# Moving the ordering of routing weights, the table loads and the last groups of a fused graph and mixture-of-experts kernel

**Trace summary.** How to read it: one execution, slowest core, us unless ns; L and a number is a source line. 1 busy time by engine, 2 the same in 40 slices (tenths; PEclk the granted TensorE clock), 3 DMA queues, 4 the chain that set the end, 5 groups by cost and what they waited for, 6 DMA issues and landing times.

```text
span 2450.6 us, 46313 instructions
## 1 busy us (share of the span) xinstructions
PE 2231.4 (91%) x12337; PEld 1895.0 (77%) x12338; DVE 1788.4 (73%) x4960; ACT 1298.3 (53%) x1898; POOL 1413.5 (58%) x1508
## 2 busy tenths in 40 slices
PE   3999999999999999995888888886869999999997
PEld 2888888888888888874777777776758878888885
DVE  8666666666666666635888888887757888888775
ACT  3223232232232232226777777776547777777775
POOL 5555555555555545533555555554457777777885
PEclk9999999999999999997999999998979999999998
DMA  5444544555555656646787778788644688777640
GB/s 197 129 146 126 154 150 132 161 141 153 168 147 161 170 153 162 166 110 195 238 242 239 240 237 236 245 249 264 184 106 92 135 172 174 154 170 164 126 89 5
DMA packets 189493, 409.54 MB, mean 167 GB/s; under 512 B 74874, under 2 KB 92734, under 8 KB 189386
## 3 DMA queue, kind: packets, MB, share of 16 engines
q0 software_dynamic: 83248, 206.89, 35.1%
q1 hardware_dynamic: 106202, 202.19, 26.1%
HBM read 252.97 MB, written 228.91 MB: 197 GB/s over the span
## 4 chain that ended last, share of the span: by engine, by line
PE 59%; DVE 12%; issue 11%; DMA 8%; POOL 6%; ACT 2%; DVEq 1%; POOLq 1%; SPq 0%; ACTq 0%
PE hp L1555 36%; PE agg L1573 6%; PE pu L1714 5%; DMA rows_t<-normed,tok_T 4%; PE tp L1703 3%; PE pu L1715 3%; DVE x L1248 2%; POOL counted L691 2%; DVE z_t L1286 1%; DVE glu_e L1516 1%; DVE xnT_lo L1273 1%; DMA where_t<-where 1%; PE dp L1740 1%; PE tg L1741 1%; PE tg L1740 1%
## 5 line engine op out<-in xcount | busy, mean ns | idle before, releaser
L1555 PE MATMUL hp<-w_hi,aggT_hi 128*128 128x512 f32 x1264 | 403.4, 400 | 0.0
L1555 PE MATMUL hp<-w_lo,aggT_hi 128*128 128x512 f32 x1264 | 397.4, 395 | 0.0
L1555 PE MATMUL hp<-w_hi,aggT_lo 128*128 128x512 f32 x1264 | 397.1, 395 | 0.0
L1555 PEld LDWEIGHTS hp<-w_hi,aggT_lo 128*128 128x128 f32 x1264 | 237.2, 188 | 58.1
L1555 PEld LDWEIGHTS hp<-w_lo,aggT_hi 128*128 128x128 f32 x1264 | 237.1, 188 | 57.5
L1555 PEld LDWEIGHTS hp<-w_hi,aggT_hi 128*128 128x128 f32 x1264 | 231.7, 188 | 50.8
L837 POOL DMA_INDIRECT out<-sum_t,tok_T x105 | 167.3, 1593 | 110.0 <-DVE sum_t L1472 82.6
L887 ACT ACTIVATE x_e<-dst_rows,affine 128x1024 f32<-128x1024 f32 x79 | 98.3, 1245 | 245.2 <-DVE affine L1176 245.2
L660 POOL DMA_INDIRECT acc_t<-acc,where_t x79 | 82.9, 1050 | 234.9 <-DVE minus_mean L1257 169.2
L563 POOL DMA_INDIRECT src_rows<-in_x,edge_idx x79 | 96.5, 1222 | 198.2 <-DMA src_keys<-in_keys 185.5
L590 POOL DMA_INDIRECT where<-edge_no_two,first_idx_two x79 | 81.8, 1035 | 215.9 <-DVE first_idx_two L1170 206.9
(11 more groups left out here) (237 smaller groups left out, 6310.6 us busy)
## 6 DMA issues: line engine op xcount, KB each, us to landing
acc<-result SPq DMA_DIRECT2D x79, 520.0 KB, 5.1
x_in<-in_x SPq DMA_DIRECT2D x79, 512.0 KB, 4.8
normed<-xn SPq DMA_DIRECT2D x78, 512.0 KB
out<-z_t SPq DMA_DIRECT2D x78, 512.0 KB
up_raw<-in_up SPq DMA_DIRECT2D x18, 287.0 KB, 5.2
src_keys<-in_keys SPq DMA_DIRECT2D x79, 64.0 KB, 2.9
w_raw<-in_w SPq DMA_DIRECT2D x8, 512.0 KB, 9.2
first<-down_d SPq DMA_DIRECT2D x1, 4096.0 KB, 16.9
```

Of the source, the lines that this page charges most:

```text
L1555: mm = pe.matmul(out_ap[:, c0:c1], left, right[:, c0:c1], start=s, stop=e)
```

**Timings so far.**

| what | value |
| --- | --- |
| time, median of 3 runs | 2466.28 us (2463.96 to 2466.32) |
| the profiled execution's own time | 2452.41 us |
| its span in the trace | 2450.6 us |
| TensorE busy | 2231.4 us (91%) |
| VectorE busy | 1788.4 us (73%) |
| GpSimd busy | 1413.5 us (58%) |
| ScalarE busy | 1298.3 us (53%) |
| edge stage, about | 0 to 1087 us |
| routing stage, about | 1087 to 1770 us |
| expert stage, about | 1796 us to the end |
| 1500 to 1700 us: VectorE, TensorE busy | 174.77 us, 173.15 us |
| GpSimd idle ahead of its gather, three and four steps after the group's count began | 3.49 us, 3.35 us |
| `minus_mean` of VectorE in the step after a count | starts at 1655.95 us, lasts 0.15 us |
| landing of `acc_t<-acc,where_t`, median of 79 | 5.6 us |
| landing of `listed<-tok,place_idx`, median of 76 | 5.0 us |

**Computes.**

```python
# N = E = 10000, D = 1024, hidden 64, 8 routed and 2 shared experts, top 2
h = layernorm(x) @ W
e = exp(-leaky_relu((h @ a_l)[src] + (h @ a_r)[dst], 0.1))
h_prime = segment_sum(e[:, None] * h[dst], src) / (segment_sum(e, src)[:, None] + 1e-5)
x = x + elu(h_prime)
y = layernorm(x)
weights, indices = top_k(softmax(y @ gate_w + gate_b), 2)
def swiglu(i, w1, b1, w2, b2, w3, b3):
    return (silu(y @ w1[i] + b1[i]) * (y @ w2[i] + b2[i])) @ w3[i] + b3[i]
shared = mean over the 2 shared experts of swiglu
routed = sum over the 2 chosen experts of weight * swiglu
x = x + shared + routed
```

**Modification.**

- GpSimd orders the weights of a group at step 6 of the group, behind its second list write, and no longer at step 4 behind the count; SyncE's store of `chosen` moves with it. The last two groups are handled apart.
- The `second` table is loaded from ScalarE's queue inside the last steps of the routing stage (one part at step 75, the rest at step 77), and no longer from SyncE's queue after its last steps. `xn` and `xnT_hi` are placed earlier in memory, so that `second` covers them and no longer the shared tables.
- The last two groups have places and tokens in buffers of their own; the last group is picked, classified and put in the list ahead of the last tile's gated unit and down product, and so are the counts and the table of tiles.
- SyncE loads the shared tables at step -3 of the routing stage, no longer ahead of its first step.
- The last expert tile's down product goes into the banks `tp` and `pu`, and does not wait for the sums of the tile before it.

```diff
@@ -190,14 +190,14 @@
                 acc_t = tile(route, "acc_t", [P, 2, ROW])
                 x_in = tile(route, "x_in", [P, 2, D])
                 exp_y = tile(route, "exp_y", [P, D])
+                xn = tile(route, "xn", [P, 2, D])
+                down_b_raw = xn[0:KB, 1, :]
+                xnT_hi = tile(route, "xnT_hi", [P, 2, KD, P], f32r)
                 shared_hi = tile(route, "shared_hi", [P, D], f32r)
                 shared_lo = tile(route, "shared_lo", [P, D], f32r)
                 down_b = tile(route, "down_b", [P, D], f32r)
                 z_t = tile(route, "z_t", [P, 2, D])
                 x1 = tile(route, "x1", [P, 4, D])
-                xn = tile(route, "xn", [P, 2, D])
-                down_b_raw = xn[0:KB, 1, :]
-                xnT_hi = tile(route, "xnT_hi", [P, 2, KD, P], f32r)
                 xnT_lo = tile(route, "xnT_lo", [P, 2, KD, P], f32r)
                 up_b = tile(route, "up_b", [P, 2, P + NE], f32r)
                 up_b_raw = x1[0:KB, 0, 0:2 * (P + NE)].rearrange("p (w n) -> p w n", w=2)
@@ -231,8 +231,8 @@
                 place_idx = tile(route, "place_idx", [P, GROUP], i32)
                 place_i = tile(route, "place_i", [P, 3, GROUP], i32)
                 tok = tile(route, "tok", [P, GROUP], i32)
-                last_places = tile(route, "last_places", [P, GROUP], i32)
-                last_tok = tile(route, "last_tok", [P, GROUP], i32)
+                last_places = tile(route, "last_places", [P, 2, GROUP], i32)
+                last_tok = tile(route, "last_tok", [P, 2, GROUP], i32)
                 two_classes = tile(route, "two_classes", [P, 2, NC])
                 over = tile(route, "over", [P, CAP])
                 tiles_of = tile(route, "tiles_of", [P, 1])
@@ -331,9 +331,23 @@
 
             return in_group(g) < GROUP
 
+        def at_end(g):
+
+            return isinstance(g, int) and g >= GROUPS - 2
+
         def places_of(g):
 
-            return last_places if is_last(g) else place_idx
+            return last_places[:, g - (GROUPS - 2), :] if at_end(g) else place_idx
+
+        def is_final(j, c):
+
+            return isinstance(j, int) and j * 4 + c == BT - 1
+
+        def outputs_of(j, c):
+
+            if is_final(j, c):
+                return tp[:, :], pu[:, :, :].rearrange("p u n -> p (u n)")
+            return dp[:, :], tg[:, :]
 
         def wait(eng, semaphore, value):
 
@@ -491,7 +505,9 @@
                 if is_tile(j, c + 5, TL) and (not isinstance(j, int) or c >= -3):
                     sp.wait_ge(S["x1_ready"], s + 4)
                     load_x(s + 5, (c + 5) % 2)
-                if is_group(j, c, 4):
+                if is_group(j, c, 6) and not at_end(j + (c - 6) // GROUP):
+                    store_chosen(j + (c - 6) // GROUP)
+                if is_group(j, c, 4) and at_end(j + (c - 4) // GROUP):
                     store_chosen(j + (c - 4) // GROUP)
                 if is_tile(j, c + 3, TL):
                     sp.wait_ge(S["xn_ready"], s + 4)
@@ -499,12 +515,13 @@
 
             sp.wait_ge(S["acc_added"], 16 * CH)
             sp.wait_ge(S["dn_stored"], 32 * (DNN + 1))
-            for l, to in enumerate((shared_hi, shared_lo)):
-                for i in range(NS):
-                    sp.dma_start(to[i * H:(i + 1) * H, :].bitcast(f32), down_d[NE + i, l, :, :]
-                                 ).then_inc(S["shared_loaded"], 16)
             for c in range(-4, ROUTE_FROM):
                 route_step(0, c)
+                if c == -3:
+                    for l, to in enumerate((shared_hi, shared_lo)):
+                        for i in range(NS):
+                            sp.dma_start(to[i * H:(i + 1) * H, :].bitcast(f32), down_d[NE + i, l, :, :]
+                                         ).then_inc(S["shared_loaded"], 16)
                 if c == 1:
                     sp.wait_ge(S["bias_ready"], 1)
                     for r, b in enumerate((routed_b_hi, routed_b_lo)):
@@ -522,14 +539,6 @@
                         sp.dma_start(down_d[0:NE, 1, 32 * r, :], bias_d[r, :, :]).then_inc(S["routed_saved"], 16)
                 route_step(0, c)
 
-            sp.wait_ge(S["square_ready"], TL)
-            sp.wait_ge(S["x1_ready"], TL)
-            sp.wait_ge(S["routed_saved"], 32)
-            sp.dma_start(second[:, 0:EARLY, :].bitcast(f32), down_rows[:, 0:EARLY, :]).then_inc(S["second_loaded"], 16)
-            sp.wait_ge(S["down_done"], TL)
-            for u in range(2):
-                sp.wait_ge(xn_stored[u], 16 * TURNS[u])
-            sp.dma_start(second[:, EARLY:NE, :].bitcast(f32), down_rows[:, EARLY:NE, :]).then_inc(S["second_loaded"], 16)
             for c in range(TL, TL + 6):
                 route_step(0, c)
             sp.wait_ge(S["table_known"], 1)
@@ -709,8 +718,9 @@
 
             def copy_tokens(g):
 
-                if is_last(g):
-                    order.done(pool.tensor_copy(last_tok[:, 0:in_group(g)], tok_ids[:, g * GROUP:TL]))
+                if at_end(g):
+                    n = in_group(g)
+                    order.done(pool.tensor_copy(last_tok[:, g - (GROUPS - 2), 0:n], tok_ids[:, g * GROUP:g * GROUP + n]))
                     order.wait()
                     return
                 wait(pool, S["list_written"], g * (16 * GROUP))
@@ -728,7 +738,7 @@
                 pool.sem_inc(S["gathers_begun"], 1)
                 pool.indirect_dma_start(
                     out=listed, out_offset=bass.IndirectOffsetOnAxis(ap=places_of(g)[:, i:i + 1], axis=0),
-                    in_=(last_tok if is_last(g) else tok)[:, i:i + 1], in_offset=None, bounds_check=NC * CAP * P - 1, oob_is_err=False
+                    in_=(last_tok[:, g - (GROUPS - 2), :] if at_end(g) else tok)[:, i:i + 1], in_offset=None, bounds_check=NC * CAP * P - 1, oob_is_err=False
                     ).then_inc(S["list_written"], 16)
 
             def route_step(j, c):
@@ -736,18 +746,23 @@
                     gather_acc(j, c + 5)
                 if is_tile(j, c + 3, TL):
                     power_of(j, c + 3)
-                if is_group(j, c, 8):
+                if is_group(j, c, 8) and not at_end(j + (c - 8) // GROUP):
                     write_list(j + (c - 8) // GROUP, 3)
                 if is_group(j, c, 4):
                     g = j + (c - 4) // GROUP
                     count(g)
-                    if is_last(g):
+                    if at_end(g):
+                        if not is_last(g):
+                            order_weights(g)
                         for i in range(in_group(g)):
                             write_list(g, i)
-                    order_weights(g)
+                        if is_last(g):
+                            order_weights(g)
                 for i in range(GROUP - 1):
-                    if is_group(j, c, 5 + i) and not is_last(j + (c - 5 - i) // GROUP):
+                    if is_group(j, c, 5 + i) and not at_end(j + (c - 5 - i) // GROUP):
                         write_list(j + (c - 5 - i) // GROUP, i)
+                if is_group(j, c, 6) and not at_end(j + (c - 6) // GROUP):
+                    order_weights(j + (c - 6) // GROUP)
 
             def constants():
 
@@ -1020,8 +1035,21 @@
             with act.Fori(0, ROUTE_LOOP) as j:
                 for v in range(4):
                     route_step(j, v + ROUTE_FROM)
+            def load_second(e0, e1):
+
+                act.dma_start(second[:, e0:e1, :].bitcast(f32), down_rows[:, e0:e1, :]).then_inc(S["second_loaded"], 16)
+
             for c in range(4 * ROUTE_LOOP + ROUTE_FROM, TL + 6):
                 route_step(0, c)
+                if c == TL - 4:
+                    act.wait_ge(S["square_ready"], TL)
+                    act.wait_ge(S["routed_saved"], 32)
+                    load_second(0, EARLY)
+                if c == TL - 2:
+                    act.wait_ge(S["up_done"], TL)
+                    for u in range(2):
+                        act.wait_ge(xn_stored[u], 16 * TURNS[u])
+                    load_second(EARLY, NE)
 
             for u in range(2):
                 act.wait_ge(z_stored[u], 16 * TURNS[u])
@@ -1044,7 +1072,7 @@
                 act.wait_ge(S["down2_done"], t + 1)
                 act.wait_ge(S["w_ready"], t + 1)
                 wait(act, sum_added[c % 2], (j * 2 + c // 2) * 16)
-                act.activation(sum_t[:, c % 2, :], dp[:, :], ACT.Identity, scale=w_two[:, c % 4, 0:1]
+                act.activation(sum_t[:, c % 2, :], outputs_of(j, c)[0], ACT.Identity, scale=w_two[:, c % 4, 0:1]
                                ).then_inc(S["left_ready"], 1)
 
             def xT(j, c):
@@ -1368,7 +1396,7 @@
                 order.done(dve.tensor_tensor(out=place_i[:, 1, 0:n], in0=place_i[:, 1, 0:n],
                                              in1=place_i[:, 2, 0:n], op=ALU.bitwise_or))
                 order.wait()
-                if not is_last(g):
+                if not at_end(g):
                     wait(dve, S["list_written"], g * (16 * GROUP))
```

(77 more changed lines are left out.)

**Effect.** New time over old: 0.9956, so close to no change.

The kernel after takes 2454.4 us (median, 2448.31 to 2458.28), against 2463.96 us for the kernel before in the same comparison (2457.94 to 2476.97): 9.6 us less, ratio 0.9956 with a 95% interval of 0.9937 to 0.9975.

The account below looks back on a forecast made before the run. VectorE was taken as the routing stage's busiest engine, with GpSimd joining the chain once in four tiles. Savings of 12 + 2 + 7 + 2.5 = 23.5 us gave about 2443 us, range 2424 to 2458.

Parts of the forecast that it names:

- The loop: Routing stage: moving the ordering saves VectorE's wait for ScalarE's relu, 0.65 us a group for 18 groups, about 12 us.
- the strongest way to the other side: Routing: late-stored weights hold VectorE's buffer, costing 1.5 us in each of 18 groups; about 2472 us; slower given 0.05.
- The late gather: Routing stage: GpSimd's gather behind the ordering of the weights starts some 2.2 us late once per group.
- the idle 3.49 us: Routing stage: GpSimd idles 3.49 us two steps after the old ordering, so the moved work fits there.
- The start of the routing stage: First gather of accumulated rows took 8.43 us beside the shared tables' loads, against a median of 5.6: 2 us back.
- The seam: Routing to expert stage: last list write took 8.39 us beside second table's load; earlier list and load give 7 us.
- The end: Last down product, between two sums, hides behind the sum before it in banks of its own: 2.5 us.

Follow-up runs that it names:

- both middle parts: Kernel before plus second table from ScalarE's queue (xn, xnT_hi placed earlier) and last groups, counts, table of tiles ahead of last tile; 2457.81 us, ratio 0.9991.

**Why the prediction was right in its direction and wrong in its size.**

The forecast was 23.5 us less (2443 us); the kernel became 9.6 us faster (ratio 0.9956, 0.9937 to 0.9975). The main cause of the measured gain lies at the seams of the stages, not in the routing loop. With the ordering of the weights put back at its old place, so that only the changes at the start, the seam and the end are left, the kernel took 0.9941 (0.9926 to 0.9955) of the time before, no slower than with all of the change. In the traces of before and after the start of the routing stage became 4.3 us shorter, the stretch with the first table's load 3.4 us, the seam to the expert stage 1.2 us and the last four sums 3.5 us, 12.4 us in all, while the loop gained nothing: its group of four steps went from 31.55 to 32.01 us, and its 72 tiles took 4.3 us longer. The measured 2454.4 us lies within the range of 2424 to 2458 us because the range was wide: half of the forecast stood on a term that gave nothing.

- **The loop, forecast at 12 us less: this step failed.** It said that the ordering of the weights fits into GpSimd's idle time two steps later, and that VectorE's wait for ScalarE's relu, 0.65 us a group, then goes. That wait did fall, from 16.7 to 6.1 us between 1100 and 1690 us. But at the new place the store of `chosen` is issued at 1672.21 us, and VectorE needs that tile free at 1673.4 us for the next group: it waited 14.4 us in 16 groups, 0.9 us each. The sum had this wait at nothing. With the ordering put back at its old place, all else as after, that wait was gone, the group was 31.52 us, and the kernel took 0.9941 of the time before, no slower than after; with the expert numbers in a tile of their own, so that VectorE waits for no store there, the group was 31.37 us and the kernel took 0.9930 (0.9912 to 0.9949). The prediction had named this as the strongest way to the other side, at 1.5 us a group and beyond the relu wait; it happened at 0.9 us and ate the gain without making the kernel slower.
- **The late gather and the idle 3.49 us.** The prediction put the gather behind the ordering 2.2 us late. It started 2.45 us behind the start of VectorE's mean, in the median of the groups, but the gathers of the other steps start 1.1 us behind theirs, so 1.3 us was lateness. The prediction placed the ordering in 3.49 us in which GpSimd idles two steps later, with no word on its length there. At the old place it took 1.2 us, at the new one 2.9 us, since two of its operations of 0.2 us took 0.90 and 1.21 us and ended with VectorE's residual operations. It still nearly fits: the next gather starts 1.36 us behind the mean of its step, 0.2 us more than before. The Trainium skill, "SBUF — State Buffer", section "Who interferes with whom", says that a VectorE instruction with two SBUF inputs contends with a GpSimd instruction that reads SBUF, that the shared ports are an exclusive lock, and that the order of issue decides who blocks. With that rule the trace agrees: both residual operations read two SBUF tiles, and the GpSimd operations that ran beside VectorE's `xnT_lo`, with one input in PSUM, took 0.2 us.
- **The landing of a small store.** The stores of `chosen` (8 KB) landed 1.9 us after issue in the median after the change, 1.8 before. The Trainium skill, "DMA: Bandwidth & Descriptors", section "Anatomy of one DMA — SWDGE (gpsimd) path", puts the fixed cost of a transfer on that path at about 2.0 us, most of it the receipt of the write. The trace agrees with the size, though this is a store from SyncE's queue. A store that takes 1.9 us and is issued 1.2 us ahead of its buffer's next use must be waited for.
- **What the move did give, and the prediction had not counted:** SyncE stood still for the weights just ahead of the load of the first table (4 MB). With the move it issues that load at 1685.33 instead of 1690.13 us, and the six tiles around it take 57.52 instead of 60.92 us. Not all of these 3.4 us are the move's: over all traces the six tiles take 57.5 and 59.6 us with the move, and 59.6 to 61.4 us without it. The times do not tell the whole move from nothing: 0.9956 with it, 0.9941 without.
- **The start of the routing stage, forecast at 2 us, gave more.** The first gather landed in 4.16 us instead of 8.43 with the shared tables' loads put behind it; over the traces the routing stage's first mean starts at 1118.7 to 1119.8 us with the loads ahead and at 1114.1 to 1116.3 us with the loads behind.
- **The seam, forecast at 7 us, was too large.** The prediction counted an earlier list and an earlier load of the second table, and the two do not add. The second table's load taken out of the way, alone, gave 4.7 us at the seam (71.91 to 67.26 us) and 0.9978 of the time; the last groups ahead of the last tile, alone, gave 1.0003. The earlier list only puts another chain on top, the table of tiles, which goes out on SyncE behind the last tile's output (from 1777.60 us on) and must come back before TensorE starts. In the kernel after, the seam was 70.72 us. Its last classification waited 2.2 us for a store of `chosen` that took 6.41 us beside the second table's load, but with both middle parts alone the same wait was 2.35 us and the seam 67.41 us, so that wait does not explain the difference. Of the 3.3 us between these two kernels, 0.85 us is VectorE's wait for the store of the group before, which came with the move; the rest was not traced.
- **The end, forecast at 2.5 us, was about right.** The last down product no longer stands between the last two sums. The last four sums take 20.2 to 22.5 us where it waits for the sums, and 16.7 to 18.3 us where it has banks of its own.

What stays open: the parts measured by themselves (start and end 0.9986, 0.9975 to 0.9997; both middle parts 0.9991, 0.9978 to 1.0004) make about 0.9977 together, some 5.7 us, and the kernel that has just these measured 0.9941 (0.9926 to 0.9955) in five executions. Its stage times (4.0 us at the start, 3.2 us at the seam and 2.0 us at the end, each against the trace of before) make 9.3 us, or 0.9962. The rest was not traced to a stage, and why the parts together gave more than each by itself is not shown. Nor is it settled whether the slow pairs of steps in the loop, each some 3 to 5 us longer than an undisturbed pair, depend on the ordering's place: three of the six traces with the ordering at step 4 have them, and neither of the two with it at step 6, but one execution of each was traced. In one of them, with only the start and the end changed, the chain shows a gather that took 9.38 us to land.

**What to carry to other kernels.**

When work is moved into an engine's idle time, follow its result to the last reader: a store that leaves later frees its buffer later, and the first writer of that buffer pays the landing. A separate tile for the part that the next round writes early costs one small copy and takes the store off the chain. At a seam, list every chain that must end before the next stage begins: the one that is shortened gives only the distance to the next.

**What the runs showed of the hardware.**

- Operations of 0.2 us on GpSimd took 0.90 and 1.21 us (medians of 16 groups) beside VectorE's residual operations of 1.22 us on two SBUF tiles, and 0.2 us beside one that reads PSUM: where a small operation is placed decides its length.
- Transfers of a few KB landed late beside a load of MB. With the second table's second part (1.5 MB) issued on SyncE's queue 4 us ahead of it, the store of the table of tiles on the same queue, 1 KB at most in a part, landed in 8.47 us; with that part issued from ScalarE's queue 21 us ahead of it, in 2.63 us. On GpSimd's queue the last list write landed in 8.39 us beside the second table's load and in 4.66 us with the load issued earlier. A load of 0.5 KB, issued on SyncE's queue just behind the 4 MB of the first table, landed in 16.99 us before and 18.60 us after, against a median of 7.2 us before.
- The seam ends at the lower of TensorE's two clocks. In the kernel after TensorE was busy 0.48 us between 1780 and 1790 us, and the granted clock of that stretch was 0.53; from 1790 to 1800 us it was 0.50, which is 1.2 GHz, and eight transposes took 1.94 us there, against 1.03 us between 1810 and 1820 us, at 1.00 or 2.4 GHz.
